# A two-FFN and state-space kernel: four blocks of the second router in the mixer's pipeline in place of five, in a new order

## The chip, the cores and the metric

The kernel runs on one core of a Trainium2 chip. The metric is device time in microseconds of one execution. Times are compared between medians of several runs; a profile is one further execution, with the time of every instruction.

## The reference

`x` holds 4 sequences of 1024 tokens with 128 features, in float32. Three steps follow each other, and each takes a layer norm of `x` first:

```
x = x + 0.5 * ffn(layernorm(x))      # shared expert + 2 of 8 experts per token
x = x + attn(layernorm(x))           # mixer, then a gated FFN of width 352
x = x + 0.5 * ffn(layernorm(x))      # the same weights once more
```

`ffn` adds a shared gated expert (128 to 256 to 128) to a routed part: a softmax over 8 logits picks two experts a token, their weights are normed to 1, and each expert is again a gated 128-256-128 network. `attn` is a state-space mixer with 4 heads of 64 and 16 states: one input projection gives a gate z, a convolved u, B, C and a step dt; the scan along the sequence is a damped rotation (`w = S*(w - dt*A*y + dt*B*u)`, `y = y + dt*w`, with `S = 1/(1+dt²A)`), read out with C, gated by silu(z) and projected back. Behind it come a norm and a gated FFN with silu.

## The kernel before

The 4096 tokens are cut into 8 blocks of 512 (`NB`), each of 4 tiles of 128; two blocks make a sequence. The program has three stages, and five engines that run their own instruction streams, bound together by semaphores alone.

*First FFN* (up to about 264 us). For each block the router computes logits, the two largest, and by counting the place of every token in its expert's region; POOL then scatters each tile's rows into a buffer in HBM (`xs`) with one indirect DMA per tile and choice, eight per block (`pool_scatter`, line 709). The shared expert runs beside it. Then 72 tiles of sorted rows are loaded, pass the experts on PE, and POOL scatters the answers back to token order (`ys`).

*Mixer* (264 to 620 us). It is a software pipeline over the 8 blocks. Each engine has a list written out in a function `body(at)`; `in_order` (line 392) calls it for n from -8 to 16, and `do(work, at(k))` issues a step for block n+k if there is one. So within one turn of the list, steps of several blocks alternate, and the order of the list and the shifts k are the schedule. The lists stand at lines 647 (POOL), 948 (ACT), 1332 (DVE) and 1900 (PE). Engines issue strictly in order: a step that waits holds all that stands behind it on its engine. PE's results go to 8 PSUM banks, which several steps share by the table `pb`; calls of `after(pe, semaphore, value)` make a PE step wait until a bank's last user has read it.

What a block does, by the names of the steps. `combined_block` adds the first FFN's answers; `stats_of`, `norms` and `z_norm` norm it; `z_features`, `zt_copy` turn it features-first; `project_dt`, `project_u`, `project_z`, `project_bc` project it. On the step's way ACT runs `dt_parts`, `softplus_exp`, `softplus_ln`, POOL adds the two parts (`dt_sum`, line 631), ACT goes on with `theta`, `root`, `inverse_ln`, `inverse_exp`, POOL multiplies (`angle_in`, line 635), then `arctan`, DVE's `phase_sums` and `sine_args`, ACT's `sine_c`, `sine_b`, and DVE's `c_features` and `b_features` (line 1213). `make_gram`, `token_major`, `state_sum`, `outputs` are the scan in four tiles, with `gram_copy`, `state_update` (line 1270) and `outputs` on DVE. `gated_output`, `out_project`, `mixed`, `tail`, `h_norm`, `h_features`, `gate_up`, `ffn_hidden`, `down`, `ffn_add` (line 1314) are the rest; `ffn_add` ends the block.

*Second FFN* (from 620 us). Its router for the first `EARLY` blocks (here 5) is a part of the mixer's lists: `route_stats`, `route_rstd`, `route_rows` (line 1394), `route_xt`, `route_copy`, `route_logits`, `route_choice` (lines 1402 to 1424), `route_rank`, `route_places` and `route_scatter`, four calls a block with two scatters each. In the second FFN a pair of scatters first waits until all earlier ones have landed (line 708). The last blocks' routers (here 3) run after the mixer, between turns of the shared expert (`pe_ffn_again`, `dve_ffn_again`), and POOL issues their scatters behind the mixer's list (`pool_ffn`). Only when all rows have landed does SP load the sorted tiles, and the experts begin.

Of the kernel before, what the change touches and what calls it, by code (L numbers as in the profile page):

```python
# [10 lines left out]
ALU = mybir.AluOpType  # L11
# [18 lines left out]
EARLY = 5  # L30
# [15 lines left out]
FC = 3  # L46
# [42 lines left out]
def macaron(nc, A, out):  # L89
    ctx = ExitStack()  # L90
    with ctx:
# [106 lines left out]
        def ps_answers(p):  # L198
# [309 lines left out]
        def pool_mixer(pool, ffn_own):  # L508
# [119 lines left out]
            def dt_sum(b, q):  # L628
                n = SQ * b + q
                pool.wait_ge(softplus_parts, n + 1)  # L630
                pool.tensor_tensor(t1[q], t0[q], t1[q], ALU.add).then_inc(dt_ready, 1)

            def angle_in(b, q):
                pool.wait_ge(inv_ready, SQ * b + q + 1)
                pool.tensor_tensor(t2[q], t2[q], t4[q], ALU.mult).then_inc(angle_in_ready, 1)

# [132 lines left out]
        def act_mixer(act):  # L769
# [178 lines left out]
            def body(at):  # L948
                do(theta, at(-5))
                do(hnt_copy, at(-8))  # L950
                do(root, at(-5))
                do(sine_c, at(-6))
                do(h_start, at(-7))
                do(sine_b, at(-6))
                do(inverse_ln, at(-5))
                do(inverse_exp, at(-5))
                do(silu_gate, at(-8), 0)
                do(silu_gate, at(-8), 1)
                do(c_places, at(-6))
                do(silu_gate, at(-8), 2)  # L960
                do(silu_u, at(-5), 1)
                do(silu_u, at(-5), 0)
                do(silu_z, at(-5), 0)
                do(silu_bc, at(-5))
                do(tm_copy, at(-6), 0)
                do(silu_z, at(-5), 1)
                do(tm_copy, at(-6), 1)
                do(arctan, at(-5))
                do(zt_copy, at(-4))
                do(decays, at(-5))  # L970
                do(route_copy, early(at(-9)))
                do(dt_parts, at(-4))
                do(softplus_exp, at(-4))
                do(tm_copy, at(-6), 2)
                do(softplus_ln, at(-4))
                do(z_norm, at(-3))
                do(tm_copy, at(-6), 3)
                do(bc_copy, at(-4))
# [114 lines left out]
        def dve_mixer(dve, combine, ffn_own):  # L1093
# [53 lines left out]

            def log_sums(b, q):
# [13 lines left out]
                dve.tensor_tensor(t0[q], t5, t3[q], ALU.subtract).then_inc(logs_ready, 1)  # L1162

# [168 lines left out]
            def body(at):  # L1332
                do(b_between, at(-4))
                do(route_stats, at(-7))
                do(ffn_hidden, at(-6), 0)
                do(ffn_hidden, at(-6), 1)
                do(mixed, at(-5))
                do(ffn_hidden, at(-6), 2)
                do(state_update, at(-5), 3)
                do(stats_of, at(3))  # L1340
                do(route_rows, not_last(at(-7)))
                do(gram_copy, at(-4), 0)
                do(bc_squares, at(-3))
                do(gram_copy, at(-4), 1)
                do(combined_block, at(4))
                do(state_update, at(-4), 0)
                do(phase_sums, at(-3))
                do(sine_args_c, at(-3))
                do(route_choice, early(at(-8)))
                do(gram_copy, at(-4), 2)  # L1350
                do(state_update, at(-4), 1)
                do(bc_normed, at(-3))
                do(outputs, at(-4), 0)
# [278 lines left out]
        def pe_mixer(pe):  # L1632
# [115 lines left out]
            def make_gram(b, q, k):  # L1748
# [8 lines left out]
                if k == 2:  # L1757

                    after(pe, tm_ready, TT * n + 2)
# [427 lines left out]
```

## Time and profile before

| | |
|---|---|
| runs | 842.25, 842.68, 855.72 us; median 842.68 us |
| profiled execution | 849.46 us, of which the span from first to last instruction is 847.3 us |
| mean granted TensorE clock | 0.91 |
| busy in the span | PE 654.9 us (77%), DVE 543.5 (64%), POOL 519.0 (61%), ACT 413.0 (49%) |
| mixer | from 264.35 us (first `combined_block`) to 619.69 us (last `ffn_add`) |
| first expert tile of the second FFN | 687.21 us |

An engine's busy time is the time in which it ran an instruction; a share near one over a stretch means that the engine sets the pace there. PE's matmuls overlap, so its busy time is not its peak. The granted clock is 1 at full speed (2.4 GHz) and 0.5 at the lower level (1.2 GHz); a mean between says how long each lasted. In a row in order of time, the bracket at the end tells how long the engine had been idle before the instruction, and who ended that.

### The profile page before, as it was taken

The numbers are of one execution on the slowest core, as the hardware profiler recorded it, in microseconds if no ns is written. First come the engines' busy times: TensorE is split into PE (matmuls) and PEld (weight loads), VectorE is DVE, ScalarE is ACT, GpSimd is POOL, SyncE is SP. The second block draws the span as 40 slices with busy tenths as digits, with TensorE's granted clock in tenths as the row PEclk, the third lists the DMA queues.
The fourth block names the chain that finished last, engine by engine and source line by source line (L and its number), as shares of the span: only waits on it lengthen the run. The fifth ranks groups of instructions, "written<-read, shape, count | busy, mean of one in ns | idle before, by whom it ended". The sixth has DMA issues, their size and how long they took to land.

```text
span 847.3 us, 13695 instructions
## 1 busy us (share of the span) xinstructions
PE 654.9 (77%) x3768; PEld 475.8 (56%) x3768; DVE 543.5 (64%) x1730; ACT 413.0 (49%) x713; POOL 519.0 (61%) x656
## 2 busy tenths in 40 slices
PE   2558489889880657989999998989869969897930
PEld 2335257777770224656675766667536658776720
DVE  5545356445545787887989999998535535454418
ACT  1212124443430899997999998752122224343310
POOL 3875573556554675895978879777644425555640
PEclk9987789999995769879999998999979989999985
DMA  9311122222214100000000000000001122222218
GB/s 268 132 49 39 41 68 73 73 75 76 74 46 152 47 0 1 1 2 1 1 2 1 2 14 14 13 20 21 26 26 32 57 63 76 83 71 68 69 44 269
DMA packets 55512, 46.34 MB, mean 55 GB/s; under 512 B 8456, under 2 KB 51053, under 8 KB 55440
## 3 DMA queue, kind: packets, MB, share of 16 engines
q1 hardware_dynamic: 46736, 28.54, 12.1%
q0 software_dynamic: 8704, 16.93, 6.1%
q8 instruction: 34, 0.56, 0.3%
q14 instruction: 38, 0.31, 0.1%
HBM read 25.30 MB, written 21.19 MB: 55 GB/s over the span
## 4 chain that ended last, share of the span: by engine, by line
PE 41%; DVE 15%; issue 10%; ACT 10%; another core or an unknown queue 8%; POOL 7%; DMA 6%; DVEq 1%; POOLq 0%; SPq 0%; ACTq 0%
DMA xs<-rows,pos 4%; POOL xs L709 4%; PE ps_tr L1641 3%; PE ps_tr L2043 3%; PE ps_go L2030 3%; PE ps_go L1641 3%; DVE x L1529 2%; PE ps_go L1991 2%; PE ps_a L1981 2%; PE ps_b L2019 2%; PE ps_b L1983 1%; PE ps_a L2017 1%; PE ps_go L2043 1%; PE ps_a L2019 1%
## 5 line engine op out<-in xcount | busy, mean ns | idle before, releaser
L725 POOL DMA_INDIRECT ys<-arena,dest x144 | 140.8, 978 | 128.7 <-DVE arena L1521 61.6
L709 POOL DMA_INDIRECT xs<-rows,pos x128 | 126.7, 990 | 90.0 <-issue 31.0
L2030 PE MATMUL ps_go<-ident,hid 128*128 128x128 f32 x288 | 43.8, 274 | 21.0 <-ACT arena L1034 18.6
L1034 ACT ACTIVATE arena<-ps_go 128x512 f32<-128x512 f32 x72 | 43.0, 597 | 31.8 <-remote 25.0
L1005 ACT ACTIVATE silu_a<-ps_a 128x512 f32<-128x512 f32 x32 | 19.1, 596 | 80.1 <-PE ps_a L1981 47.0
L2030 PEld LDWEIGHTS ps_go<-ident,hid 128*128 128x128 f32 x288 | 34.2, 140 | 35.8 <-issue 23.7
L2043 PE MATMUL ps_tr<-w_down_e,arena 128*128 x384 | 50.7, 275 | 0.0
L2043 PEld LDWEIGHTS ps_tr<-w_down_e,arena 128*128 128x128 f32 x384 | 46.7, 192 | 0.0
L1478 DVE TENSOR_TENSOR hid<-silu_a,ps_b 128x512 f32<-128x512 f32 x32 | 21.9, 687 | 36.9 <-PE ps_b L1983 19.2
L1511 DVE TENSOR_TENSOR hid<-silu_a,ps_b 128x512 f32<-128x512 f32 x36 | 24.7, 685 | 29.8 <-issue 16.8
L1511 DVE TENSOR_TENSOR hid<-silu_a,ps_a 128x512 f32<-128x512 f32 x36 | 24.7, 686 | 29.6 <-issue 16.9
L1521 DVE COPY arena<-ps_tr 128x256 f32<-128x256 f32 x48 | 20.4, 424 | 34.5 <-remote 25.3
L1017 ACT ACTIVATE xt_hi<-ps_tr 128x256 fp32r<-128x256 f32 x48 | 18.5, 386 | 45.2 <-PE ps_tr L2004 28.2
L1812 PE MATMUL ps_go<-arena,state 128*128 128x128 f32 x128 | 32.1, 335 | 7.8 <-DVE us L1281 6.9
L1025 ACT ACTIVATE silu_a<-ps_a 128x512 f32<-128x512 f32 x36 | 21.6, 599 | 33.8 <-PE ps_a L2019 21.9
L1991 PEld LDWEIGHTS ps_go<-w_shared_down,hid 128*128 128x128 f32 x256 | 32.6, 202 | 8.6 <-issue 8.6
L1025 ACT ACTIVATE silu_a<-ps_b 128x512 f32<-128x512 f32 x36 | 21.5, 597 | 32.6 <-PE ps_b L2019 18.9
L2017 PE MATMUL ps_a<-up_hi,xt_hi 128*128 x72 | 32.1, 446 | 5.0 <-DVE xt_lo L1496 2.9
L1991 PE MATMUL ps_go<-w_shared_down,hid 128*128 128x128 f32 x256 | 32.8, 283 | 1.7 <-DVE x L1483 1.7
L1942 PE MATMUL ps_tr<-ident,rows 128*128 128x128 f32 x64 | 13.9, 358 | 25.5 <-DVE rows L1394 19.8
L1812 PEld LDWEIGHTS ps_go<-arena,state 128*128 128x128 f32 x128 | 22.0, 206 | 20.1 <-issue 14.3
L2017 PE MATMUL ps_b<-up_hi,xt_hi 128*128 x72 | 31.4, 436 | 1.5 <-DVE xt_lo L1496 1.5
(366 smaller groups left out, 2029.0 us busy)
## 6 DMA issues: line engine op xcount, KB each, us to landing
arena<-xs SPq DMA_DIRECT2D x144, 65.0 KB
rows<-ys SPq DMA_DIRECT2D x8, 512.0 KB, 4.1
arena<-ys SPq DMA_DIRECT2D x8, 512.0 KB, 7.6
ys<-arena,dest POOLq DMA_INDIRECT x144
x<-in_L_attn_x SPq DMA_DIRECT2D x8, 256.0 KB, 4.6
arena<-in_L_ffn_ew SPq DMA_DIRECT2D x4, 512.0 KB, 6.3
xs<-rows,pos POOLq DMA_INDIRECT x128
out<-x SPq DMA_DIRECT2D x8, 256.0 KB, 4.1
```

Of the source, the lines that this page charges most:

```text
L709: pool.indirect_dma_start(xs, bass.IndirectOffsetOnAxis(pos[:, n, i:i + 1], 0), rows[:, n * TT + i % TT, :], None).then_inc(scattered, 16)
L725: pool.indirect_dma_start(ys, bass.IndirectOffsetOnAxis(dest[:, i:i + 1], 0), y_out[:, p % YRING, j, :], None, bounds_check=2 * TOK - 1, o ...
L1025: act.activation(silu_a[:, p % 2, :].rearrange("p (j h) -> p j h", j=2), ps_pair[p % 2][:, :, 0:HID], ACT.Silu).then_inc(silu_e_done, 1)
L1034: act.activation(hid_t[:, p % 2, :], ps_d, ACT.Copy).then_inc(ht_ready, 1)
L1511: dve.tensor_tensor(hid[:, p % 2, 0, :].rearrange("p (j h) -> p j h", j=2), silu_a[:, p % 2, :].rearrange("p (j h) -> p j h", j=2), ps_pai ...
L1641: r = pe.matmul(target, weights(k), zt[:, shift:shift + BT], start=(k == 0), stop=(k == taps - 1))
L1812: pe.matmul(pb["o"][:, at], state[:, k % 2, p * P:(p + 1) * P], cfs[:, q, k * P:(k + 1) * P], start=True, stop=False)
L1991: r = pe.matmul(ps_d[:, t * P:(t + 1) * P], hid[:, turn % 2, k, t * P:(t + 1) * P], w_shared_down[:, k, :], start=(k == 0), stop=(k == 1))
L2017: pe.matmul(target, xt_hi[:, p % 2, mine], hi, start=True, stop=False)
L2019: r = pe.matmul(target, xt_lo[:, p % 2, mine], hi, start=False, stop=True)
L2030: r = pe.transpose(ps_d[:, at:at + P], hid[:, p % 2, 0, at:at + P], ident[:, :])
L2043: r = pe.matmul(ps_answers(p)[:, j * P:(j + 1) * P], hid_t[:, p % 2, at:at + P], w_down_e[:, bass.ds(which[2 * p + j], 1), k, :].rearrange ...
```

## The change

`EARLY` goes from 5 to 4: the router and the scatters of block 4 leave the mixer and run with those of blocks 5 to 7 in the second FFN. The two elementwise steps `dt_sum` and `angle_in` move from POOL to DVE with the same operands. All four lists are written anew, the steps that share PSUM banks are spread over them in another way, and the waits of `after` follow the new banks and order. No step computes anything else.

```diff
-EARLY = 5
+EARLY = 4
...
         pb = {
-            "zt": banks[5], "dt": banks[6], "u": (banks[4], banks[6]), "z": (banks[0], banks[7]),
-            "bc": banks[3], "bct": banks[3], "rep_c": banks[6], "rep_b": banks[3],
-            "tm": (banks[6], banks[2], banks[7], banks[0]),
-            "gram": (banks[5], banks[4], banks[2], banks[1]),
-            "ds": (banks[6], banks[4], banks[2], banks[1]),
-            "o": banks[5], "mix": banks[7], "hnt": banks[4], "down": banks[6],
-            "gate": (banks[1], banks[5], banks[5]), "up": (banks[2], banks[0], banks[3]),
-            "rx": banks[3], "rl": banks[0], "rk": banks[7],
+            "zt": banks[0], "dt": banks[2], "u": (banks[3], banks[4]), "z": (banks[5], banks[6]),
+            "bc": banks[6], "bct": banks[3], "rep_c": banks[0], "rep_b": banks[2],
+            "tm": (banks[6], banks[4], banks[7], banks[3]),
+            "gram": (banks[5], banks[6], banks[3], banks[2]),
+            "ds": (banks[1], banks[0], banks[7], banks[7]),
+            "o": banks[5], "mix": banks[0], "hnt": banks[1], "down": banks[0],
+            "gate": (banks[7], banks[6], banks[3]), "up": (banks[1], banks[5], banks[2]),
+            "rx": banks[2], "rl": banks[4], "rk": banks[6],
...
# POOL: dt_sum and angle_in go
             def body(at):
+                do(bc_spread, at(-4))
+                do(h_add, at(-6))
                 do(bc_conv, at(-3))
+                do(gated_output, at(-5), 0)
                 do(gated_output, at(-5), 1)
+                do(c_relative, at(-4))
+                do(route_scatter, early(at(-8)), 0)
                 do(norms, at(-1))
-                do(route_scatter, early(at(-9)), 0)
-                do(route_rstd, at(-7))
-                do(route_scatter, early(at(-9)), 1)
-                do(angle_in, at(-3))
+                do(route_scatter, early(at(-8)), 1)
+                do(bc_norms, at(-3))
+                do(route_scatter, early(at(-8)), 2)
                 do(log_refs, at(-3))
-                do(bc_norms, at(-3))
-                do(c_relative, at(-4))
                 do(tail, at(-5))
                 do(h_norm, at(-5))
-                do(h_add, at(-5))
-                do(route_scatter, early(at(-9)), 2)
-                do(dt_sum, at(-2))
-                do(bc_spread, at(-3))
-                do(route_scatter, early(at(-9)), 3)
-                do(gated_output, at(-4), 0)
+                do(route_scatter, early(at(-8)), 3)
+                do(route_rstd, at(-6))
...
# ACT, the new list (all lines +)
do(dt_parts, at(-5)); do(softplus_exp, at(-5)); do(softplus_ln, at(-5))
do(inverse_ln, at(-6)); do(inverse_exp, at(-6)); do(tm_copy, at(-7), 2)
do(decays, at(-6)); do(arctan, at(-6)); do(bc_copy, at(-5)); do(z_norm, at(-4))
do(tm_copy, at(-7), 3); do(hnt_copy, at(-8)); do(theta, at(-5))
do(sine_c, at(-6)); do(sine_b, at(-6)); do(silu_gate, at(-8), 0); do(h_start, at(-7))
do(silu_gate, at(-8), 1); do(route_copy, early(at(-9))); do(silu_u, at(-5), 0)
do(c_places, at(-6)); do(silu_gate, at(-8), 2); do(silu_z, at(-5), 1)
do(silu_u, at(-5), 1); do(silu_z, at(-5), 0); do(tm_copy, at(-6), 0)
do(silu_bc, at(-5)); do(zt_copy, at(-4)); do(tm_copy, at(-6), 1); do(root, at(-5))
...
# DVE
+            def dt_sum(b, q):
+                n = SQ * b + q
+                dve.wait_ge(softplus_parts, n + 1)
+                dve.tensor_tensor(t1[q], t0[q], t1[q], ALU.add).then_inc(dt_ready, 1)
+            def angle_in(b, q):
+                dve.wait_ge(inv_ready, SQ * b + q + 1)
+                dve.tensor_tensor(t2[q], t2[q], t4[q], ALU.mult).then_inc(angle_in_ready, 1)
# DVE, the new list (all lines +)
do(b_features, at(-6)); do(b_diagonal, at(-6)); do(b_between, at(-6))
do(ffn_hidden, at(-8), 0); do(ffn_hidden, at(-8), 1); do(mixed, at(-7))
do(ffn_hidden, at(-8), 2); do(log_sums, at(-5)); do(bc_squares, at(-5))
do(state_update, at(-7), 3); do(route_choice, early(at(-9)))
do(gram_copy, at(-6), 0); do(state_update, at(-6), 0); do(gram_copy, at(-6), 1)
do(bc_normed, at(-5)); do(ffn_add, at(-8)); do(route_stats, at(-8))
do(gram_copy, at(-6), 2); do(dt_sum, at(-4)); do(stats_of, at(1)); do(angle_in, at(-5))
do(outputs, at(-6), 0); do(state_update, at(-6), 1); do(gram_copy, at(-6), 3)
do(state_update, at(-6), 2); do(combined_block, at(2)); do(phase_sums, at(-5))
do(sine_args_c, at(-5)); do(route_rows, not_last(at(-8))); do(sine_args_b, at(-5))
do(outputs, at(-6), 1); do(route_places, early(at(-9))); do(c_features, at(-5))
...
# PE, one of some twenty steps whose waits change with the banks
                if c == 1:
-                    after(pe, oy_ready, min(2 * (n + 1) + 2, 2 * NB))
-                    after(pe, tm_ready, min(TT * (n + 1) + 4, TT * NB))
-                    after(pe, silu_g_done, FC * (n - 1) + 3)
-                    after(pe, logits_read, NB + min(n - 2, EARLY))
+                    after(pe, bc_raw_ready, min(n + 4, NB))
+                    after(pe, oy_ready, min(2 * (n + 1) + 2, 2 * NB))
+                    after(pe, rank_read, NB + min(n - 1, EARLY))
+                    after(pe, gram_ready, min(TT * (n + 1) + 2, TT * NB))
+                    after(pe, silu_g_done, FC * (n - 1) + 2)
+                    after(pe, hf_ready, FC * (n - 1) + 2)
# PE, the new list (all lines +)
do(gate_up, at(-8), 0); do(project_u, at(-5), 0); do(gate_up, at(-8), 1)
do(route_xt, early(at(-9))); do(out_project, at(-7)); do(project_z, at(-5), 1)
do(gate_up, at(-8), 2); do(project_z, at(-5), 0); do(state_sum, at(-7), 3)
do(token_major, at(-6), 0); do(token_major, at(-6), 1); do(z_features, at(-4))
do(make_gram, at(-6), 0); do(bc_tokens, at(-5)); do(state_sum, at(-6), 0)
do(route_logits, early(at(-9))); do(project_dt, at(-4)); do(make_gram, at(-6), 1)
do(make_gram, at(-6), 2); do(down, at(-8)); do(token_major, at(-6), 2)
do(outputs, at(-6), 0); do(outputs, at(-6), 1); do(state_sum, at(-6), 1)
do(project_bc, at(-4)); do(make_gram, at(-6), 3); do(state_sum, at(-6), 2)
do(token_major, at(-6), 3); do(project_u, at(-4), 1); do(h_features, at(-7))
do(outputs, at(-6), 2); do(outputs, at(-6), 3); do(route_rank, early(at(-9)))
do(bc_features, at(-5))
```

## Rows read from the trace of the kernel before

**Rows 1.** The table of busy time by stretch of the mixer.

```profile
core 0: us, PE busy (x) PEld busy (x) DVE busy (x) ACT busy (x) POOL busy (x), PEclk, DMA share, GB/s
264.00:322.00 58.00, 28.42 (x79) 12.94 (x80) 46.76 (x168) 44.88 (x68) 38.75 (x71) 0.67 0.19 60
322.00:400.00 78.00, 70.76 (x370) 46.55 (x369) 62.13 (x134) 69.51 (x112) 54.11 (x86) 0.89 0.00 1
400.00:506.00 106.00, 105.18 (x620) 70.95 (x618) 99.15 (x257) 99.76 (x161) 87.52 (x122) 1.00 0.01 4
506.00:547.00 41.00, 38.70 (x217) 26.28 (x218) 39.09 (x101) 31.87 (x51) 33.65 (x41) 0.92 0.04 14
547.00:620.00 73.00, 61.48 (x416) 45.22 (x416) 57.24 (x200) 24.72 (x43) 53.19 (x55) 0.98 0.06 21
```

**Rows 2.** Groups of DVE, 400 to 506 us: busy, mean ns, idle.

```profile
L1270 DVE SCALAR_TENSOR_TENSOR state<-state,decay,state_new 128x256 f32<-128x256 f32 x12 | 7.6, 632 | 0.4
```

**Rows 3.** POOL in order of time: start, length, what, idle before.

```profile
635.98 1.09 POOL L709 DMA_INDIRECT xs<-rows,pos  x1 [4.89 <-DVE pos L1441]
...
661.74 0.95 POOL L709 DMA_INDIRECT xs<-rows,pos  x1 [2.79 <-DMA xs<-rows,pos]
...
681.49 0.96 POOL L709 DMA_INDIRECT xs<-rows,pos  x1 [1.59 <-DMA xs<-rows,pos]
```

**Rows 4.** PE in order of time, last down-projection, first expert tile.

```profile
611.86 2.94 PE L1876 MATMUL ps_tr<-w_down,arena 128*128 128x128 f32 x24 [0.77 <-DVE arena L1308]
...
687.21 0.93 PE L2004 MATMUL ps_tr<-ident,arena 128*128 128x128 f32 x2 [6.94 <-DMA arena<-xs]
```

**Rows 5.** DVE in order of time, ends of the mixer and the shared expert.

```profile
598.89 0.16 DVE L1301 SCALAR_TENSOR_TENSOR hsm<-hsm,hmv 128x4 f32<-128x4 f32 x1
...
617.99 1.12 DVE L1394 TENSOR_SCALAR rows<-x,mv,rstd 128x128 f32<-128x128 f32 x4 [6.18 <-POOL rstd L699]
619.01 0.68 DVE L1314 TENSOR_TENSOR x<-x,ps_tr 128x512 f32<-128x512 f32 x1
...
631.19 1.12 DVE L1394 TENSOR_SCALAR rows<-x,mv,rstd 128x128 f32<-128x128 f32 x4 [1.67 <-POOL rstd L699]
...
680.31 0.69 DVE L1483 TENSOR_TENSOR x<-x,ps_go 128x512 f32<-128x512 f32 x1 [2.21 <-PE ps_go L1991]
```

**Rows 6.** POOL in order of time, 577 to 632 us.

```profile
599.36 0.96 POOL L709 DMA_INDIRECT xs<-rows,pos  x1 [0.30 <-issue]
600.35 1.28 POOL L609 TENSOR_TENSOR hsm<-hsm,minus_half 128x4 f32<-128x4 f32 x1
...
628.72 0.96 POOL L709 DMA_INDIRECT xs<-rows,pos  x1 [0.30 <-issue]
```

**Rows 7.** DVE in order of time, block 3's choice.

```profile
581.46 0.18 DVE L1402 TENSOR_TENSOR logits<-ps_a,rb 128x32 f32<-128x32 f32 x1
...
583.72 0.19 DVE L1424 TENSOR_TENSOR chosen<-hot 128x32 bf16<-128x32 f32 x1
```

**Rows 8.** Groups of ACT, 264 to 620 us: busy, mean ns, idle.

```profile
L882 ACT ACT_TABLE_LOAD x8 | 10.3, 1283 | 0.1
```

**Rows 9.** Single lines: count: ns min/median/max, first and last start us.

```profile
L631 POOL TENSOR_TENSOR hid<-hid x4: 1265/1318/1398, 307.2 to 518.0; 128x512 f32<-128x512 f32 x4
...
L1162 DVE TENSOR_TENSOR hid<-arena,hid x4: 692/784/1649, 313.2 to 531.1; 128x512 f32<-128x512 f32 x4
...
L1402 DVE TENSOR_TENSOR logits<-ps_a,rb x5: 177/178/186, 476.9 to 601.5; 128x32 f32<-128x32 f32 x5
```

**Rows 10.** DVE in order of time, line 1213 of blocks 3 and 7.

```profile
420.66 0.68 DVE L1213 TENSOR_TENSOR hid<-hid,ps_b 128x512 f32<-128x512 f32 x1
...
568.51 0.68 DVE L1213 TENSOR_TENSOR hid<-hid,ps_b 128x512 f32<-128x512 f32 x1
```

**Rows 11.** DVE in order of time, 517 to 523 us.

```profile
517.54 1.75 DVE L1143 TENSOR_SCALAR bc_n<-bc_n 128x8 f32<-128x8 f32 x1
...
522.82 2.53 DVE L1441 CAST pos<-pos_f 128x8 uint32<-128x8 f32 x1
```

More of the change, by code:

```diff
@@ L948, in body @@
             def body(at):
+                do(dt_parts, at(-5))
+                do(softplus_exp, at(-5))
+                do(softplus_ln, at(-5))
+                do(inverse_ln, at(-6))
+                do(inverse_exp, at(-6))
+                do(tm_copy, at(-7), 2)
+                do(decays, at(-6))
+                do(arctan, at(-6))
+                do(bc_copy, at(-5))
+                do(z_norm, at(-4))
+                do(tm_copy, at(-7), 3)
+                do(hnt_copy, at(-8))
                 do(theta, at(-5))
-                do(hnt_copy, at(-8))
-                do(root, at(-5))
                 do(sine_c, at(-6))
+                do(sine_b, at(-6))
+                do(silu_gate, at(-8), 0)
                 do(h_start, at(-7))
[L954 to L957, printed above, removed]
                 do(silu_gate, at(-8), 1)
+                do(route_copy, early(at(-9)))
+                do(silu_u, at(-5), 0)
                 do(c_places, at(-6))
                 do(silu_gate, at(-8), 2)
+                do(silu_z, at(-5), 1)
                 do(silu_u, at(-5), 1)
-                do(silu_u, at(-5), 0)
                 do(silu_z, at(-5), 0)
+                do(tm_copy, at(-6), 0)
                 do(silu_bc, at(-5))
-                do(tm_copy, at(-6), 0)
-                do(silu_z, at(-5), 1)
+                do(zt_copy, at(-4))
                 do(tm_copy, at(-6), 1)
[L968 to L978, printed above, removed]
+                do(root, at(-5))
             in_order(body)
@@ L1345, in body @@
[L1345 to L1353, printed above, removed]
-                do(gram_copy, at(-4), 3)
-                do(state_update, at(-4), 2)
-                do(route_places, early(at(-8)))
@@ new lines, in body @@
+                do(ffn_hidden, at(-8), 2)
+                do(log_sums, at(-5))
+                do(bc_squares, at(-5))
+                do(state_update, at(-7), 3)
+                do(route_choice, early(at(-9)))
+                do(gram_copy, at(-6), 0)
+                do(state_update, at(-6), 0)
+                do(gram_copy, at(-6), 1)
+                do(bc_normed, at(-5))
+                do(ffn_add, at(-8))
+                do(route_stats, at(-8))
+                do(gram_copy, at(-6), 2)
@@ new lines, in body @@
+                do(dt_sum, at(-4))
+                do(stats_of, at(1))
+                do(angle_in, at(-5))
+                do(outputs, at(-6), 0)
+                do(state_update, at(-6), 1)
+                do(gram_copy, at(-6), 3)
+                do(state_update, at(-6), 2)
+                do(combined_block, at(2))
+                do(phase_sums, at(-5))
+                do(sine_args_c, at(-5))
+                do(route_rows, not_last(at(-8)))
+                do(sine_args_b, at(-5))
+                do(outputs, at(-6), 1)
@@ L1365, in dve_mixer @@
+                do(route_places, early(at(-9)))
+                do(c_features, at(-5))
             dve.wait_ge(mixer_const, MIXER_CONST)
@@ L1931, in body @@
-                do(token_major, at(-4), 0)
-                do(project_z, at(-3), 1)
-                do(token_major, at(-4), 1)
-                do(bc_tokens, at(-3))
+                do(gate_up, at(-8), 0)
+                do(project_u, at(-5), 0)
+                do(gate_up, at(-8), 1)
+                do(route_xt, early(at(-9)))
+                do(out_project, at(-7))
+                do(project_z, at(-5), 1)
+                do(gate_up, at(-8), 2)
+                do(project_z, at(-5), 0)
@@ new lines, in body @@
+                do(state_sum, at(-7), 3)
+                do(token_major, at(-6), 0)
+                do(token_major, at(-6), 1)
+                do(z_features, at(-4))
+                do(make_gram, at(-6), 0)
+                do(bc_tokens, at(-5))
+                do(state_sum, at(-6), 0)
+                do(route_logits, early(at(-9)))
+                do(project_dt, at(-4))
+                do(make_gram, at(-6), 1)
+                do(make_gram, at(-6), 2)
+                do(down, at(-8))
@@ new lines, in body @@
+                do(token_major, at(-6), 2)
+                do(outputs, at(-6), 0)
+                do(outputs, at(-6), 1)
+                do(state_sum, at(-6), 1)
+                do(project_bc, at(-4))
+                do(make_gram, at(-6), 3)
+                do(state_sum, at(-6), 2)
+                do(token_major, at(-6), 3)
+                do(project_u, at(-4), 1)
+                do(h_features, at(-7))
+                do(outputs, at(-6), 2)
+                do(outputs, at(-6), 3)
+                do(route_rank, early(at(-9)))
```

184 lines of the change are left out of this document (67 added, 117 removed).

## The prediction

> **What bounds the kernel now.** I read the table of stretches first, for what limits each part of the mixer (264 to 620 us); then the order of time on POOL, PE and DVE around its end and through the start of the second FFN; then single lines for prices. In the middle of the mixer PE is busy 105.18 of 106 us at full clock, and DVE with 99.15 and ACT with 99.76 have little left [rows 1]. Three blocks pass there (line 1270 runs four times a block and counts 12) [rows 2], some 35 us each. From 322 to 400 us ACT (69.51 of 78) is nearly as full as PE, whose clock is partly at its lower level; behind 547 us nobody is full [rows 1].
>
> The second FFN's start hangs on POOL. The scatters of the three late blocks go in pairs, and each pair waits until the one before has landed: the first starts at 635.98, the seventh at 661.74, the last of twelve at 681.49 [rows 3]. That is 11 steps in 45.51 us, 4.14 us each (4.29 up to the seventh, 3.95 after it). The shared expert ends at 680.31 + 0.69 = 681.0 [rows 5], under the last pair, and the first expert tile is transposed at 687.21, behind an idle 6.94 us that a DMA ends [rows 4]. So every pair added to that queue lies on the path.
>
> **The late scatters.** Block 4's router (a copy on ACT, 16 small steps on PE and 23 on DVE) and its eight scatters leave the mixer and join the queue: four pairs more, 4 x 4.14 = 16.5 us. Against it: today block 4's last mixer scatter is issued at 628.72 [rows 6], POOL's rstd of block 7 stands behind it, and the DVE norm ahead of the first late routing idles 1.67 us for that [rows 5]. With no scatters left there the norm goes at once. Net **+14.9 us**; bounds 4 x 3.95 - 2 x 1.67 = 12.5 and 4 x 4.29 = 17.2. The router's own work stretches the shared expert by no more than its choice on DVE, 2.45 us [rows 7]; the scatter queue, then over 14 us past the shared expert's end, covers it. Without that cover it would cost those 2.45.
>
> **The drain.** Today the last scatters hold POOL, in order, ahead of two steps of the end. (a) The last down-projection ends at 611.86 + 2.94 = 614.80 [rows 4], yet its addition starts at 619.01: DVE has line 1394 of block 6 ahead of it, which idled 6.18 us for POOL's rstd [rows 5], itself behind scatters. In the new order no scatter stands beside block 7's tail: -4.2 us. (b) The last block's `tail` starts at 600.35, as the scatter of 599.36 frees POOL [rows 6]; its input was there at 598.89 + 0.16 = 599.05 [rows 5]: -1.3. (c) Block 3's choice holds DVE from 581.46 to 583.91 [rows 7], between two state updates of block 7 on which the last outputs wait; the new order routes one period sooner: -2.5. Sum **-8.0**. What is late next is the chain h_norm, gate, down of the last block, which stays. Bounds: (a) alone, and 10.2 us, if one more pair ahead of `gated_output` (two scatters of 0.96 and a gap of 0.3) counts too.
>
> **The fill.** ACT's new order puts `softplus_ln` beside `inverse_ln`, and `inverse_exp` beside `decays`, and lets `root` share a load with the next block's softplus: of eight table loads a block seven are left, by the two functions' order. A load is 1283 ns [rows 8]. Where ACT sets the pace, in the first three blocks, that is 3 x 1.28 = **-3.8 us**. Later PE and DVE cover it: nothing. Bounds: 0, if DVE, which takes over `dt_sum` and `angle_in`, is late where POOL was not; and -8, if ACT's wait for POOL's two sums goes too, some 1.3 us a block and more.
>
> The rows show a load for Exp behind every Ln of that chain, at line 882 once in each of the eight blocks. The Trainium skill (ScalarE: Activation LUTs, "Table sets: the hidden batching unit") has one set that holds both, so that Ln followed by Exp would need one load. By that, the new run from root to decays would save two loads more a block, 2 x 1.28 x 3 = 7.7 us in the fill; the trace speaks against it.
>
> **The steady part.** DVE takes `dt_sum` and `angle_in` from POOL, where the first took 1.27 to 1.40 us; the nearest DVE row (line 1162, two SBUF operands of that size) took 0.69 to 1.65 [rows 9]. I take 0.69, its undisturbed value, since most of its kind lie there: +1.4 a block; bounds 1.4 and 3.3. The router now falls in four full periods (blocks 0 to 3) at some 3.4 us of DVE each (choice 2.45, places about 0.9); the 106 us window held one of them, as the mixer's first choice is at 476.9 [rows 9]. With three, and 3 x 1.4, DVE would have 99.15 + 6.8 + 4.1 = 110 us for three blocks, 36.7 each: it passes PE's 35. Four such periods are 146.8. Today the same four, from line 1213 of block 3 to that of block 7, took 568.51 - 420.66 = 147.9 [rows 10], because one was stretched: two tiny DVE instructions took 1.75 and 2.53 us beside scatters, where their neighbours take 0.2 [rows 11], and PE's clock fell (0.92 over that stretch of 41 us, so some 6.6 us at the lower level) [rows 1]. So **-1.0**; bounds -5 (no such stretch) and +14 (the first rival). The bank map and the many changed waits I cost at nothing: walked through, the outputs of a block wait on DVE, not on banks. The cover is DVE's fullness; gone, a bank asked for too early would cost one PE step, up to the 2.94 us of a down-projection, a block [rows 4].
>
> The Trainium skill (SBUF — State Buffer, "Who interferes with whom") says that a DVE instruction with two SBUF inputs contends with a GpSimd one that reads SBUF. It speaks against putting these two sums on DVE; with both at the longest value of the row above, each block would pay 1.9 us more.
>
> **Sum.** 14.9 - 8.0 - 3.8 - 1.0 = +2.1 us. The profiled execution took 849.46 us (span 847.3), so 851.6; the median of the runs is 842.68, 6.8 below the profiled one, so **844.8**, say 845.
>
> **Rivals.** (1) *DVE starves PE.* Place: the four full periods with a router. Each time DVE runs late, PE waits at `outputs`, and its clock can fall for some 7 us, as today in the stretch from 506. For it: DVE at 36.7 over PE's 35, and the stretched rows; against: POOL's 87.52 us for three blocks [rows 1] lose 2.6 each. Price: an event like today's costs 1.75 + 2.53 - 0.4 = 3.9 us, and up to half of 6.6 for the clock, of which PE's slack takes some: 5. Three more make +15, so 860. It decides from 3 us a period; under that the drain pays for it. Chance 0.14. (2) *The mixer gains more*: ACT's lead of 8 us stays (-4.2 more), and no period is stretched (-4). For it: from 264 to 400 us PE has 37 us free; against: it is full right after. 836.6, say 836. Chance 0.22. (3) *The table rule holds*, with 7.7 us less in the fill, and cheaper pairs (3.95, -0.8): 836, or 828 with rival 2 on top. For it nothing in the rows; chance 0.04.
>
> **Numbers.** The forecast, within about 1% of no change, has 0.60. Its own range, from the terms' bounds taken two at a time: 838 to 853. For 8 in 10 I reach down over rival 2 and up to most of rival 1: 833 to 858. 2% is 17 us here, about what this measurement can tell from no change (the three runs spread over 13 us). Faster needs under 825.8: 0.04, rivals 2 and 3 together and more; slower needs over 859.5: 0.13, nearly all of rival 1; within: 0.83.
>
> **What would show it.** Right: 16 pairs in a row on POOL behind the mixer, 3.8 to 4.5 us apart, and the first expert tile 15 us later behind the mixer's end than today's 687.21 - 619.69 = 67.5 [rows 4, 5]; seven table loads a block; no idle of 6 us on DVE ahead of the last addition; from line 1213 of block 7 to the mixer's end about 43 us for 51. Wrong: line 1213 over 38 us apart in the routed blocks, with PE idle and at the lower clock; a mixer not at least 8 us shorter, or one shorter by 30, which only a much faster fill could give.

## The result and the profile after

The changed kernel took 855.34 us (median of 10 runs) beside 845.51 us for the kernel before on the same chip; the ratio is 1.0121, with a 95% interval of 1.0071 to 1.0172. So it is slower, by some 10 us, and by less than 2%. The forecast of 845 was for no change (+2.1 us, put on a median of 842.68 from three runs); 855.34 lies inside its range of 833 to 858.

The profiled execution of the changed kernel was one of its slower ones: 864.04 us, of which the unchanged first FFN took 6.7 us more than in the trace before. So stretches are compared, not ends. The table of busy time by stretch, columns as in [rows 1]: from the first combine to line `b_features` of block 3 (the fill), from there to that of block 7 (the four periods), on to the mixer's end (the drain), and to the first expert tile (the late routing).

```profile
271.10:421.00 149.90, 119.41 (x584) 70.83 (x584) 134.69 (x355) 126.66 (x204) 97.34 (x167) 0.88 0.07 23
421.00:576.00 155.00, 141.27 (x846) 94.38 (x846) 148.98 (x412) 122.01 (x197) 114.89 (x157) 0.98 0.04 11
576.00:623.20 47.20, 41.42 (x244) 28.86 (x242) 31.68 (x83) 11.97 (x23) 23.73 (x27) 0.96 0.04 13
623.20:702.10 78.90, 53.09 (x304) 35.84 (x305) 32.97 (x143) 16.83 (x29) 32.60 (x34) 0.89 0.12 36
```

Before, the same four stretches were 156.3, 147.9, 51.2 and 67.5 us. Each term of the prediction's sum is one of them:

| stretch | predicted | measured | 
|---|---|---|
| fill | -3.8 | 149.9 - 156.3 = -6.4 |
| four periods | -1.0 | 155.0 - 147.9 = +7.1 |
| drain | -8.0 | 47.1 - 51.2 = -4.1 |
| late routing | +14.9 | 78.9 - 67.5 = +11.4 |
| sum | +2.1 | +8.0 |

The experts' part is the same in both (160.1 and 160.2 us).

In the second row PE is down to 141.27 of 155 us where [rows 1] had it full, and DVE is at 148.98, 96%. DVE in order of time, line `b_features` of blocks 3 to 7 (it was 1213, it is 1212), as in [rows 10]:

```profile
421.01 0.67 DVE L1212 TENSOR_TENSOR hid<-hid,ps_b 128x512 f32<-128x512 f32 x1
...
459.19 0.68 DVE L1212 TENSOR_TENSOR arena<-arena,ps_b 128x512 f32<-128x512 f32 x1
...
498.55 0.68 DVE L1212 TENSOR_TENSOR hid<-hid,ps_b 128x512 f32<-128x512 f32 x1
...
537.45 0.68 DVE L1212 TENSOR_TENSOR arena<-arena,ps_b 128x512 f32<-128x512 f32 x1
...
576.06 0.68 DVE L1212 TENSOR_TENSOR hid<-hid,ps_b 128x512 f32<-128x512 f32 x1
```

The periods are 38.2, 39.4, 38.9 and 38.6 us. Before they were 34.3, 38.2, 40.9 and 34.5. What DVE waited for in those 155 us, by the view of waits (total, times, longest), is one row:

```profile
DVE hid L1167 <- ACT hid L888: 0.8, 1, 0.8
```

So DVE waits for hardly anything. The bank map and the changed waits on PE, which the prediction put at nothing, have no run to themselves; that the trace names no wait of DVE for PE here speaks against a cost of theirs in this stretch. POOL in order of time, first and last of the late pairs, for [rows 3]:

```profile
634.67 1.10 POOL L698 DMA_INDIRECT xs<-rows,pos  x1 [8.70 <-DVE pos L1442]
636.08 0.96 POOL L698 DMA_INDIRECT xs<-rows,pos  x1 [0.30 <-issue]
638.69 0.96 POOL L698 DMA_INDIRECT xs<-rows,pos  x1 [1.65 <-DMA xs<-rows,pos]
...
696.48 0.96 POOL L698 DMA_INDIRECT xs<-rows,pos  x1 [1.58 <-DMA xs<-rows,pos]
```

Sixteen pairs, 15 steps in 61.81 us, 4.12 each. PE in order of time, the first expert tile, for the last of [rows 4]:

```profile
702.12 0.45 PE L2006 MATMUL ps_tr<-ident,arena 128*128 128x128 f32 x1 [20.80 <-DMA arena<-xs]
```

The idle time ahead of it has grown from 6.94 to 20.80 us.

### The profile page after: what moved, and what is told of

Its sections match the earlier page's. It is cut to its first block, busy times and chain, and to the rows that moved or that the text cites. A ratio compares the mean times of both kernels' runs of the same rounds, so it can differ in the third digit from the quotient of the medians.

```text
span 862.3 us, 13696 instructions
## 1 busy us (share of the span) xinstructions
PE 655.9 (76%) x3768; PEld 473.4 (55%) x3768; DVE 556.5 (65%) x1746; ACT 403.6 (47%) x705; POOL 491.5 (57%) x640
## 4 chain that ended last, share of the span: by engine, by line
PE 27%; DVE 17%; POOL 17%; issue 14%; another core or an unknown queue 9%; ACT 8%; DMA 7%; POOLq 0%; DVEq 0%; SPq 0%; ACTq 0%
POOL xs L698 6%; DMA xs<-rows,pos 5%; PE ps_tr L2045 3%; PE ps_go L2032 3%; DVE x L1530 2%; PE ps_a L2021 2%; PE ps_go L1993 2%; PE ps_a L2019 2%; PE ps_go L2045 2%; PE ps_a L1983 2%; PE ps_a L2020 2%; POOL silu_a L617 2%; PE ps_b L1985 1%; POOL zs L604 1%
## 5 line engine op out<-in xcount | busy, mean ns | idle before, releaser
L698 POOL DMA_INDIRECT xs<-rows,pos x128 | 129.0, 1008 | 96.9 <-DMA xs<-rows,pos 35.1
L2032 PEld LDWEIGHTS ps_go<-ident,hid 128*128 128x128 f32 x288 | 34.8, 141 | 28.5 <-issue 13.8
L1497 DVE TENSOR_TENSOR xt_lo<-ps_tr,xt_hi 128x256 fp32r<-128x256 f32 x48 | 20.3, 423 | 36.0 <-ACT xt_hi L1006 27.0
L1512 DVE TENSOR_TENSOR hid<-silu_a,ps_b 128x512 f32<-128x512 f32 x36 | 24.6, 685 | 21.9 <-issue 11.4
L2006 PE MATMUL ps_tr<-ident,arena 128*128 128x128 f32 x96 | 20.1, 291 | 22.9 <-DMA arena<-xs 21.0
L1484 DVE TENSOR_TENSOR x<-x,ps_go 128x512 f32<-128x512 f32 x16 | 11.0, 687 | 40.1 <-remote 19.9
L543 POOL TENSOR_SCALAR arena<-bc_raw,col 128x128 f32<-128x128 f32 x32 | 26.6, 843 | 18.0 <-ACT bc_raw L824 18.0
L604 POOL TENSOR_TENSOR zs<-zs,us 128x512 f32<-128x512 f32 x16 | 22.6, 1419 | 20.4 <-DVE us L1280 20.4
```

Of the source, the lines that this page charges most:

```text
L543: r = pool.tensor_scalar(bc_tap[:, k, :], bc_raw[:, k:k + P], col[:, C_TAPBC + k:C_TAPBC + k + 1], None, ALU.mult)
L604: pool.tensor_tensor(zs[:, q, :, at], zs[:, q, :, at], us[:, q, :, at], ALU.mult).then_inc(y_ready, 1)
L698: pool.indirect_dma_start(xs, bass.IndirectOffsetOnAxis(pos[:, n, i:i + 1], 0), rows[:, n * TT + i % TT, :], None).then_inc(scattered, 16)
L1512: dve.tensor_tensor(hid[:, p % 2, 0, :].rearrange("p (j h) -> p j h", j=2), silu_a[:, p % 2, :].rearrange("p (j h) -> p j h", j=2), ps_pai ...
L2032: r = pe.transpose(ps_d[:, at:at + P], hid[:, p % 2, 0, at:at + P], ident[:, :])
```

## The experiments

Ratios are to the kernel before, timed on the same chip; the changed kernel's own is 1.0121 [1.0071, 1.0172].

**The constant alone, in the old order.**

```diff
-EARLY = 5
+EARLY = 4
```

> The kernel before with the constant EARLY at 4: the old order and bank map, but block 4 routed late. It does the one part of the change that moves scatters. By the prediction's terms: 11.4 to 14.9 us more from the mixer's end to the first expert tile (the changed kernel showed 11.4), and a drain shorter by 4 to 8 us, as no scatter stands beside block 7's last steps; together +4 to +11 us, ratio 1.005 to 1.013, first expert tile 79 to 82 us behind the mixer's end. Rival (the drain does not hang on the scatters): the mixer's end stays where it is behind `b_features` of block 7 (51 us), and the kernel is 11 to 15 us slower, ratio 1.013 to 1.018, which would leave nothing for the new order to lose.

Ratio 1.0089 [1.0054, 1.0124]. The first expert tile came 81.3 us behind the mixer's end, +13.8; the drain was 48.0 us, -3.2; the four periods took 147.8. So the constant costs what its queue says, and the old order's drain gives back less than the 4 to 8 us expected. Most of the changed kernel's loss is in this run already.

**The order alone.** The changed kernel with `EARLY = 5`.

> The changed kernel with EARLY back at 5: the new order and bank map alone, the late queue as in the kernel before. Theory (the order gains in the fill what DVE, with two more sums, loses in the routed periods, and the constant moves the rest): first combine to line `b_features` of block 3 149 to 151 us, the four periods 154.5 to 157, from there to the mixer's end 50 to 54, as block 4's scatters and choice stand in the drain again and cost the 4 us that the changed kernel gained, and the first expert tile 66 to 69 us behind it; ratio to the kernel before 0.999 to 1.006. Rival (the order itself is a gain, and the constant has eaten it): 47 us of drain stay, ratio 0.993 to 0.998.

Ratio 1.0026 [0.9994, 1.0057]: no gain, and a loss too small to be sure of. Fill 150.0, periods 153.8, drain 54.1, late routing 63.7; the second and the last came out under what was expected (154.5 to 157, and 66 to 69). Set beside the changed kernel this is the constant's price in the new order: 54.1 to 47.1 is -7.0 in the drain, 63.7 to 78.9 is +15.2 in the late routing. The order by itself makes the drain 2.9 us longer and the late routing 3.8 shorter.

**The two sums back on POOL.**

```diff
                 do(log_refs, at(-3))
+                do(dt_sum, at(-2))
+                do(angle_in, at(-3))
...
-                do(dt_sum, at(-4))
...
-                do(angle_in, at(-5))
```

> The changed kernel with `dt_sum` and `angle_in` back on POOL, right behind `log_refs`; all else as changed. Theory 1 (DVE sets the pace of the four routed periods, and every DVE instruction there lies on the path): DVE has 2 x 0.69 = 1.4 us less a block, line `b_features` of blocks 3 to 7 comes 37.4 us apart in place of 38.8, the four periods take 149.6 for 155.1, and the kernel is 4 to 7 us faster than the changed one, so within 0.3% of 1.005 times the kernel before. Theory 2 (the new bank map and its waits on PE set the pace, DVE is full by accident): the periods stay at 38.8, and the two sums wait in POOL's order, so that the kernel is the same or up to 4 us slower than the changed one (ratio 1.012 to 1.017).

Ratio 1.0120 [1.0040, 1.0199], the four periods 157.8 us. Theory 1 missed: nothing came back, and the ratio is the one that theory 2 gave. The four periods' row, and the longest wait of DVE in them, show another reason than theory 2's:

```profile
418.10:575.90 157.80, 145.61 (x849) 96.86 (x849) 148.19 (x406) 122.26 (x198) 125.79 (x164) 0.95 0.03 11
```

```profile
DVE rows L1395 <- POOL rstd L700: 2.7, 2, 2.4
```

DVE has six instructions fewer in the window (406 for 412), and yet is busy 148.19 us for 148.98: the ones it kept became longer. It also waited 4.4 us by name, 2.7 of them for POOL's rstd, where it had waited 0.8. Hence the next two runs.

**Less DVE work, with nothing given to POOL.**

```diff
-dve.tensor_tensor(t1[q], t0[q], t1[q], ALU.add)...
+dve.tensor_tensor(t1[q][:, 0:8], t0[q][:, 0:8], t1[q][:, 0:8], ALU.add)...
-...tensor_tensor(diagonal, tile_chunks(t3[q]), tile_chunks(t1[q]), ALU.mult)
+...tensor_tensor(diagonal[:, :, :, 0:1], tile_chunks(t3[q])[:, :, :, 0:1], ...
```

> The changed kernel in which two DVE instructions of every block, `dt_sum` and `b_diagonal` (0.69 us each), work on 8 columns and on one column of 32 in place of all, so that a part of the sums and of the features is left out; POOL gets nothing in return. It is read from the mixer's stretches alone. Theory 1 (DVE sets the pace of the routed periods; the first run gave nothing because POOL's sums stretched DVE's other instructions by 4.6 us): 1.2 to 1.3 us less a period, line `b_features` of block 3 to that of block 7 in 150 us for 155.0 (149 to 151.5). Theory 2 (the bank map's waits on PE, or the order itself, set the pace): 153.5 to 155.5 as in the changed kernel.

The periods took 151.6 us, 3.4 less, at the upper edge of theory 1 (a tenth over it); periods of 36.9, 38.5, 37.3 and 38.9 us. The fourth did not shorten, so not all of DVE's time there is on the path.

**Less POOL work beside DVE.**

```diff
-pool.tensor_tensor(x[:, at, :], x[:, at, :], hb, ALU.add)...
+pool.tensor_tensor(x[:, at, 0:8], x[:, at, 0:8], hb[:, :, 0:8], ALU.add)...
```

> The changed kernel in which POOL's `h_add` adds 8 of 128 columns, so that most of that residual is left out; read from the mixer's stretches alone. DVE's own work is the same. Theory 1 (POOL's long sums with two operands stretch the DVE instruction beside them, and that lies on the path): four DVE instructions beside `h_add` lost 3.6 us over the four periods; they are at their usual length, and the four periods take 150.5 to 152.5 us for 155.0. Rival (the stretch is hidden in DVE's waits, or falls on the next POOL instruction instead): 154 to 155.5.

The four periods took 150.6 us, 4.4 less, and DVE was busy 145.39 us of them for 148.98. The last two runs stand on one profile each; the same lists unchanged took 153.8 to 155.8 us in four profiles, so both gains lie outside that spread. The place can be read directly. One `h_add` (line 626) of the changed kernel in order of time on POOL, and DVE beside it:

```profile
525.99 1.05 POOL L560 TENSOR_SCALAR arena<-bc_nn 128x1024 f32<-128x1024 f32 x1
527.01 1.69 POOL L626 TENSOR_TENSOR x<-x,arena 128x512 f32<-128x512 f32 x1
```

```profile
526.04 1.54 DVE L1187 TENSOR_TENSOR xt<-arena,phase_c 128x512 f32<-128x512 f32 x1
527.61 1.38 DVE L1188 TENSOR_SCALAR t<-xt 128x512 f32<-128x512 f32 x1
528.91 0.69 DVE L1189 TENSOR_TENSOR arena<-arena 128x512 f32<-128x512 f32 x1
```

The same instructions in this run, POOL and DVE:

```profile
519.54 1.04 POOL L560 TENSOR_SCALAR arena<-bc_nn 128x1024 f32<-128x1024 f32 x1
520.55 0.68 POOL L626 TENSOR_TENSOR x<-x,arena 128x32 f32<-128x32 f32 x1
```

```profile
519.59 1.54 DVE L1187 TENSOR_TENSOR xt<-arena,phase_c 128x512 f32<-128x512 f32 x1
521.16 0.43 DVE L1188 TENSOR_SCALAR t<-xt 128x512 f32<-128x512 f32 x1
521.50 0.69 DVE L1189 TENSOR_TENSOR arena<-arena 128x512 f32<-128x512 f32 x1
```

Line 1188 falls from 1.38 to 0.43 us with the POOL addition gone from beside it; line 1187, still beside `bc_spread` (line 560), stays at 1.54. In these rows a stretched DVE instruction ends 0.3 to 0.5 us behind the long POOL one that it met. Not every DVE instruction beside one is stretched: of 15 that lay mainly beside a `gated_output` (line 604) in the four periods, 8 lost more than 0.15 us.

**POOL's rstd ahead of the last mixer pair.**

```diff
-                do(route_scatter, early(at(-8)), 3)
                 do(route_rstd, at(-6))
+                do(route_scatter, early(at(-8)), 3)
```

> The changed kernel with POOL's `route_rstd` ahead of the fourth pair of mixer scatters instead of behind it. Theory 1 (a scatter pair still holds the end of the mixer: at 592.39 it stands ahead of block 5's rstd, the DVE norm idles 2.5 us for it and holds the last block's second outputs): from `b_features` of block 7 to the mixer's end 44 to 45 us in place of 47.1, the kernel 1 to 3 us faster than the changed one (ratio 1.009 to 1.011 to the kernel before). Rival (the last outputs wait on PE anyway): no change of that stretch, ratio 1.012.

Ratio 1.0077 [1.0045, 1.0108], drain 45.3 us. That is near what theory 1 expected, but runs of the new order that left this alone had drains of 45.0 to 47.6, so it is inconclusive.

**Late scatters without waits between pairs, and with two pairs under way.**

```diff
-                if turn >= NB and i % 2 == 0:
+                if turn >= NB and i % 2 == 0 and (turn, i) <= (NB + EARLY, 0):
```

> The changed kernel in which the late scatters wait only once, ahead of the first of them, and no longer pair for pair. Theory 1 (the late scatters' queue sets when the experts begin): the 32 late scatters go as those of the first FFN do, where 48 in a row without such a wait took 73.4 us, 1.53 each; 32 take 49 us in place of 62, the first expert tile comes 11 to 16 us sooner behind the mixer's end (63 to 68 us for 78.9), just behind the shared expert, and the kernel takes 0.994 to 1.000 times the kernel before. Rival (the landing itself is serial, the wait only shows it): the scatters are issued sooner and the last lands at the same time, the first expert tile stays 77 to 80 us behind the mixer's end, ratio 1.010 to 1.014.

> The changed kernel in which a late pair of scatters waits for the pair before the last, on two semaphores in turn, and not for the last: two pairs are under way, no more. Theory (the queue of late pairs is on the path, and what ate the gain of the run without waits is the 16 us in which DVE and ACT stood still behind a long row of scatters): a pair takes its two issues and their gaps, 2.55 us, in place of 4.13; 15 steps are 24 us shorter, and the shared expert's end becomes the bound: first expert tile 62 to 66 us behind the mixer's end in place of 78.9, ratio to the kernel before 0.992 to 0.999. Rival (any overlap of pairs stops the other engines): 73 to 78 us as without waits, ratio 1.002 to 1.010.

> The kernel before with EARLY at 4 and two late pairs under way as in the run beside it. Theory: its mixer keeps the old order's four periods of 147.8 us and the drain of 48, and the first expert tile follows the mixer's end by 62 to 66 us in place of 81.3; 862.31 - 17 = 845, a ratio of 0.985 to 0.993 to the kernel before, faster than both. Rival: as without waits, 75 us, and a ratio of 1.000 to 1.003.

In the second and third the wait is on the pair before the last, on two semaphores in turn. The ratios were 1.0031 [0.9999, 1.0064], 0.9989 [0.9951, 1.0027] and, in the old order, 1.0040 [1.0009, 1.0070]; first expert tile 75.5, 75.3 and 76.6 us behind the mixer's end. Scatters went 1.26 us apart in all three, so the waits on two semaphores hardly bit and all three were unbroken rows. The last one was issued some 15 us sooner behind the mixer's end than in the changed kernel (676.53 - 616.7 = 59.8 us for 697.74 - 623.2 = 74.5), yet the tile came only 3.4 us sooner, between what theory and rival of the first run had expected; in the other two it came where their rivals had it. The run without waits shows what took the place. PE, DVE and POOL in order of time:

```profile
648.69 0.50 PE L1993 MATMUL ps_go<-w_shared_down,hid 128*128 128x128 f32 x3
...
665.77 0.19 PE L1970 MATMUL ps_go<-chosen,earlier 128*128 128x32 bf16 x1 [14.87 <-DVE chosen L1425]
```

```profile
662.99 0.69 DVE L1484 TENSOR_TENSOR x<-x,ps_go 128x512 f32<-128x512 f32 x1 [16.09 <-remote]
```

```profile
659.87 0.96 POOL L698 DMA_INDIRECT xs<-rows,pos  x1 [0.30 <-issue]
667.35 0.96 POOL L698 DMA_INDIRECT xs<-rows,pos  x1 [6.53 <-DVE pos L1442]
```

DVE's addition needs the matmuls of line 1993, which end at 649.19 by the record, and starts 13.8 us later, 2.2 us behind the end of the row's last scatter; the trace names no releaser ("remote"). The Trainium skill says of TensorE (Perfetto Trace Analysis, "Tensor Engine Instruction (MATMUL, LD_WEIGHTS)") that the profiler computes a matmul's end from its size and does not see the real one. The trace agrees so far as the signal came 13.8 us behind the recorded end. So what stands still may be PE itself. The view of DMA queues for 648 to 663 us lists no queue but that of the scatters, so a late load of instructions shows in no row.

**Late scatters in fours.**

```diff
-                if turn >= NB and i % 2 == 0:
+                if turn >= NB and i % (2 if turn < NB + EARLY else 4) == 0:
```

> The changed kernel in which the late scatters wait for the earlier ones to land ahead of every fourth scatter, not every second. Theory (a row of scatters without a break keeps something from PE that comes from memory, as its signals to DVE and ACT came 14 to 16 us late in all three runs with unbroken rows and arrived 1 to 2 us behind a row's last scatter; a break every 5 us lets it through): four scatters take 4 x 1.26 + 1.6 = 6.7 us for 8.3, no idle over 8 us on DVE, first expert tile 65 to 69 us behind the mixer's end for 78.9, ratio to the kernel before 0.993 to 1.000. Rival (the late signals have to do with the number of scatters per time, not with breaks): idle of 10 us and more stays, 73 to 78 us.

> The kernel before with the late scatters in fours, as in the run beside it. Its 24 late scatters end at 675 or so in place of 682, under the shared expert's end at 681; so the first expert tile comes 3 to 6 us sooner behind the mixer's end (62 to 65 us for 67.5), ratio 0.993 to 0.997. Rival, as beside it: a standstill takes that back, ratio 1.000 or over.

> The kernel before with EARLY at 4 and the late scatters in fours: the constant alone, in the old order, with the cheaper queue. Theory: 81.3 us from the mixer's end to the first expert tile become 67 to 70; with 862.3 - 12.5 = 849.8 the ratio is 0.992 to 0.998. Rival: a standstill as in the unbroken rows, 75 us, ratio 1.001 to 1.005. Against the run on the kernel before it tells whether four blocks or five are the better number once the queue is cheaper: the fifth block's eight scatters then cost 13.4 us late, and save 3 to 6 in the mixer, so five should stay ahead or level.

POOL of the changed kernel with it, in order of time:

```profile
633.05 0.96 POOL L698 DMA_INDIRECT xs<-rows,pos  x1 [0.30 <-issue]
635.66 0.96 POOL L698 DMA_INDIRECT xs<-rows,pos  x1 [1.65 <-DMA xs<-rows,pos]
...
639.45 0.96 POOL L698 DMA_INDIRECT xs<-rows,pos  x1 [0.30 <-issue]
642.50 0.96 POOL L698 DMA_INDIRECT xs<-rows,pos  x1 [2.10 <-DMA xs<-rows,pos]
```

Four scatters take 6.3 to 8.2 us, and DVE's additions no longer stand idle over 3 us. The breaks also make the scatters fewer per time, so which of the two helps is not separated. The tile came at 68.6, 61.9 and 68.3 us; the ratios are 1.0005 [0.9977, 1.0034] on the changed kernel, **0.9912 [0.9878, 0.9947]** on the kernel before, and 0.9986 [0.9962, 1.0010] with four blocks in the old order. So the queue of late scatters was on the path in all of them, the kernel before too; and with the cheaper queue five blocks early stay better than four in the old order, the only one in which both were run with it. The middle one, 845.29 us beside 852.76, is ahead of both kernels. It gained more (7.5 us) than the 3 to 6 expected, 5.6 of them (67.5 to 61.9) in that stretch.

## Why the prediction was right or wrong

The range held the time, but none of the four terms came out at its size; the misses of fill and late routing (-6.1) made up for half of those of the periods and the drain (+12.0): that the time fell into the range is in part luck. By ratios the constant alone costs 0.9%, the order alone 0.3% (not clear of nothing), both together 1.2%. Of the signs named, the 16 pairs, the load saved in each block and the end of DVE's 6 us of idle were seen. The drain of 43 us and the first expert tile 15 us later were not, and two signs of a wrong forecast showed: line `b_features` over 38 us apart in all routed periods (though with the clock at 0.98), and a mixer only 3.2 us shorter.

**The steady part: the term that failed.** It was to be 4 x 36.7 = 146.8 us, against 147.9, and was 155.0. The forecast period was DVE's busy time alone. DVE's measured busy time is 148.98 / 4 = 37.2, close to it. But DVE also had 6.0 us in which it did nothing, 0.8 of them in a named wait, the rest in gaps between instructions and short waits: 5.2 us, 1.3 a period. The row from which the 36.7 came had shown as much: of 106 - 99.15 = 6.85 us [rows 1] the trace names 3.3 as waits for ACT and PE, and the other 3.5 are 1.2 a period. An engine that bounds a stretch takes its busy time and its gaps.

The second half of the step was that today's 147.9 held one period stretched by chance. It did not: the old order gave 34.3, 38.2, 40.8 or 40.9 and 34.5 to 35.4 in all five profiles of it, so the long one belongs to the order. Nor do the two stretches hold the same work: in the old order DVE's `log_sums` ran for three blocks between the two marks (18 instructions), in the new one for four (24), as one block's moved there from the fill.

That DVE sets the pace is shown, in the main, by the run that cut its own work (-3.4 us) and the one that shortened the POOL instruction beside it (-4.4). That the two sums on DVE are what made it slow is not: on POOL they cost as much, by lengthening DVE's other instructions and making it wait. DVE's busy time rose by 10.1 us over the four periods (138.9 to 149.0). By the instructions' own lengths the sums that start in the window are 4.75, the fourth router 3.2 (choice 1.56, places 1.64). The further `log_sums` is 3.1 at its shortest lengths; it hardly shows in the sum, as the old order's three were stretched by 2.6 us more than the new order's four. Stretching as a whole did not grow much: against the shortest instruction of the same source line and shape in any profile, DVE lost 18.9 us before and 19.7 after. It is on the path in both, and moved to other instructions.

**The stretched rows were read in part only.** The prediction put [rows 11] down to scatters. POOL of the kernel before at that time, in order of time:

```profile
517.00 0.96 POOL L709 DMA_INDIRECT xs<-rows,pos  x1 [0.31 <-issue]
517.98 1.28 POOL L631 TENSOR_TENSOR hid<-hid 128x512 f32<-128x512 f32 x1
...
522.48 0.96 POOL L709 DMA_INDIRECT xs<-rows,pos  x1 [0.30 <-issue]
523.46 1.28 POOL L604 TENSOR_TENSOR zs<-zs,us 128x512 f32<-128x512 f32 x1
```

The instruction of 1.75 us from 517.54 runs on beside `dt_sum` (line 631) and ends with it, the one of 2.53 us from 522.82 beside `gated_output` (line 604) and ends 0.6 us after it; beside a scatter alone a DVE instruction lost 0.2 us at most in the changed kernel's four periods. Yet both began during a scatter, and at their usual 0.2 us would have ended before the long POOL instruction started. So the scatter alone is not the cause, and the long POOL instruction alone is not either; what held them first is open. The first rival had the right engine, and the cause at most in part. Each period was 2 us over the forecast, not 3, and the clock, a part of its price, stayed at 0.98 over the four; 8 of its 15 us came.

Line 1188, a `tensor_scalar`, took 1.38 us beside POOL's addition and 0.43 without. The Trainium skill (SBUF — State Buffer, "Who interferes with whom") has the DVE forms that can collide with GpSimd: those with two SBUF inputs, and `tensor_scalar`, copy and cast where they use both port pairs. The row agrees. The two moved sums themselves took 0.67 to 0.72, as the prediction's sum had them; the loss falls on whichever instruction meets POOL, and `h_add` alone cost 3.6 us in four periods.

**The fill: right in kind, too small.** Table loads on ACT in the mixer, by line, the changed kernel (three of its lines):

```profile
L847 ACT ACT_TABLE_LOAD x8 | 10.3, 1283 | 0.1
...
L855 ACT ACT_TABLE_LOAD x7 | 9.0, 1283 | 0.0
L920 ACT ACT_TABLE_LOAD x6 | 7.7, 1283 | 0.1
```

Five lines have eight, the other two shown seven and six, and three more have five together: 58. Before it was 66, counted in the same way, so one a block is saved, as forecast. At 1283 ns, the first three blocks gain 3.85. The nine profiles of the new order had a fill of 148.4 to 150.8 us (mean 149.6), the five of the old 153.6 to 157.4 (mean 155.7): -6.1. With the sums on POOL it was 150.8, so they are worth some 1 us of the 2.3 left over. The term itself was counted too small: ahead of the mark that ends the fill stand 31 loads in every profile of the new order and 36 in every one of the old. Of the old order's 36, by line (the Exp of `decays`):

```profile
L887 ACT ACT_TABLE_LOAD x4 | 5.1, 1283 | 0.1
```

These four have no load in the new order, so blocks 0 to 3 had saved theirs by the mark, and not three; one more, on balance, only moved across it. 5 x 1.283 = 6.4 us, near the 6.1; that the whole of it came through to the end of the fill was not tested.

**The drain: half.** Term (a) came true: the last addition idles 3.04 us, for PE's down-projection and for nothing else.

```profile
596.29 1.22 DVE L1395 TENSOR_SCALAR rows<-x,mv,rstd 128x128 f32<-128x128 f32 x1 [2.51 <-POOL rstd L688]
...
622.51 0.69 DVE L1313 TENSOR_TENSOR x<-x,ps_a 128x512 f32<-128x512 f32 x1 [3.04 <-PE ps_a L1880]
```

```profile
608.19 1.02 POOL L609 TENSOR_TENSOR hsm<-hsm,minus_half 128x4 f32<-128x4 f32 x1 [6.81 <-DVE hsm L1300]
```

```profile
619.53 2.94 PE L1880 MATMUL ps_a<-w_down,arena 128*128 128x128 f32 x24 [0.77 <-DVE arena L1307]
```

Terms (b) and (c), 3.8 us of the 8.0, brought nothing. The tail no longer waits for a scatter, as (b) said, but it started 608.19 - 576.06 = 32.1 us behind line `b_features` of block 7, before 600.35 - 568.51 = 31.8 [rows 6, 10]; and the last down-projection ended 46.4 us behind that line, before 46.3 [rows 4, 10]. So nothing was gained up to there, and the whole 4.1 us is term (a). The first DVE row above is what the prediction did not see coming: block 3's last pair holds POOL up to 594.7 in the drain, the rstd stands behind it, and the DVE norm with the last outputs behind that. The holding moved one block, it did not go. And the new order has a drain 2.9 us longer to begin with (54.1 for 51.2); from there the constant takes 7.0, in the old order 3.2.

**The late scatters: the pairs right, the offset not.** Four pairs at 4.12 are 16.5 us, as forecast. What came off was 4.8 us, not 1.67: the first late scatter is issued 634.67 - 623.20 = 11.5 us behind the mixer's end, before 635.98 - 619.69 = 16.3 [rows 3, 5]. Only the idle just ahead of the norm had been counted, and the shared expert's start, which was late as well, had not: before, PE had idled 4.95 us ahead of it and ran it up to 626.3 at a granted clock of 0.50, where the changed kernel's ran at 1.00. 16.5 - 4.8 = 11.7, measured 11.4.

## What to carry to other kernels

When a change moves the bound to another engine, its period is that engine's busy time plus the gaps that it already shows where it is fullest. When two stretches between the same marks are set beside each other, count the steps in each first: a new order moves work across the marks. Before work is moved between DVE and POOL, lay the long rows of one beside the stretched rows of the other: what DVE is spared it can lose again beside POOL. A queue that waits for each transfer before the next can be on the path unseen; waiting once for every four gave 0.9% on the kernel before, and on the changed kernel brought the first expert tile from 78.9 to 68.6 us, where waiting never brought it to 75.5 only.

## What the runs showed of the hardware

An unbroken row of sixteen indirect scatters (1.26 us apart) came with a standstill behind PE's signals, 14 to 16 us long on DVE and 10 to 12 on ACT, in three runs of three; the row of eight ahead of it came with 4 to 5 us. With a break every four scatters (1.2 to 3.6 us) there was none. What was held up is open: no row of the trace names it. The first three of the old order's periods repeated within 0.1 us in five profiles, so the long period there is a matter of the order, not of luck.
